# Two graph layers on one core: where the first layer turns, masks and scales the adjacency

### What is the reference?

```python
# layer 0: attention with an additive bias and a mask
Wh = (x @ W).reshape(n, H, 64)
e = leaky_relu(e_i[:, None, :] + e_j[None, :, :], 0.2) + adj[:, :, None]
e = where(adj == 0, -inf, e)
out = einsum('ijh,jhd->ihd', softmax(e, axis=1), Wh)
x = layernorm(x + elu(out))
# layer 1: attention with logits that adj scales
logits = where(adj != 0, adj * (x @ H_v)[None, :], lowest)
x = layernorm(x + softmax(logits, axis=1) @ x)
```

### What was edited?

adj now reaches layer 0 in the windows that layer 1 already used: 16 row blocks of 32 targets, with the sources in four quarters of 2048 on 32 partitions each. GpSimd both makes the mask and adds it, for a pair of chunks at a time (128x1024). VectorE transposes the pair in 32x32 blocks into PSUM (two buffers of two chunks). ScalarE exponentiates there in place, with one bias for all rows and with the sums of the exponentials as a second output. The second load of adj and its row maxima in layer 0 are gone; the bias starts from the maximum of the first 512 rows, and once per superblock it is raised where the sums say so, over a small transfer. x, a and the store of a follow the new order of sources, and the checks between the layers compare with that order.

```diff
 def project(...):
-                    sp.dma_start(X[:, k, :, :],
-                                 x[bass.ds((u * U + k * XB) * P, XB * P), :].rearrange("(t p) d -> p t d", p=P)
-                                 ).then_inc(x_loaded[k], 16)
+                    for q in range(parts):
+                        rows = P // parts
+                        sp.dma_start(X[q * rows:(q + 1) * rows, k, :, :],
+                                     x[bass.ds((u * U + k * XB) * rows + q * QW, XB * rows), :].rearrange("(t p) d -> p t d", p=rows)
+                                     ).then_inc(x_loaded[k], 16)
...
 def fast_layer0(...):
-        gT = [ctx.enter_context(nc.psum_tensor(f"l0_gT{i}", [P, SUP], F32)) for i in range(RING)]
+        gT = [ctx.enter_context(nc.psum_tensor(f"l0_gT{i}", [P, 2, SUP], F32)) for i in range(2)]
...
+            def load(s, k):
+                gate(sp, turned, s * PAIRS + WP * (k - RING + 1), sp_passed)
+                load_window(sp, R, adj, (s + k // NW) * SUP, k % NW, R.loaded0)
+            def spread_top(s):
+                gate(sp, top_made, s + 1, sp_passed)
+                sp.dma_start(sh.top_dram.rearrange("o p -> p o"), top[:, :]).then_inc(top_stored, 16)
+                gate(sp, top_stored, s * 16 + 16, sp_passed)
+                sp.dma_start(tops[:, :], sh.top_dram.to_broadcast([P, P])).then_inc(tops_loaded, 16)
...
 # VectorE
+            def turn(s, g):
+                need(dve, hidden, s * PAIRS + (g + 1))
+                need(dve, w_made, s * T + 2 * (g - 1))
+                dve.transpose(gT[g % 2][:, :, :].rearrange("p h (b i) -> p b h i", b=WB),
+                              win[:, g // WP % RING, :, g % WP * 64:(g % WP + 1) * 64].rearrange("p b (h i) -> p b h i", h=2)
+                              ).then_inc(turned, 1)
             def weigh(s, c):
                 need(dve, at_act, s * T + (c + 1))
                 need(dve, at_pool, s * T + (c + 1))
-                need(dve, gt_made, s * T + (c + 1))
+                need(dve, exp_made, s * PAIRS + (c // 2 + 1))
...
-            def hide_zeros(s, g, it):
...
-            def row_max(s, m):
...
-            def finish_max(s, parts):
...
+            def take_top(s):
+                need(dve, exp_made, s * PAIRS + TOP_AT + 1)
+                dve.reduce_max(top[:, :], F.sums[:, :], AX.X).then_inc(top_made, 1)
+            def grow(s):
+                need(dve, tops_loaded, s * 16 + 16)
+                dve.reduce_max(grown[:, :], tops[:, :], AX.X)
+                dve.drain()
+                dve.tensor_scalar(grown[:, :], grown[:, :], 1.0, None, ALU.max).then_inc(grown_made, 1)
...
 # GpSimd
-            def hide_add(s, g, it):
...
+            def mask(s, g):
+                if g % WP == 0:
+                    k = g // WP
+                    gate(pool, window_loaded[k % RING], s * (NW // RING * 16 * Q) + 16 * Q * (k // RING + 1), pool_passed)
+                part = win[:, g // WP % RING, :, g % WP * 64:(g % WP + 1) * 64]
+                pool.tensor_scalar(hide[:, g % 2, :, :], part, 0.0, HIDDEN, ALU.is_equal, ALU.mult)
+                pool.drain()
+                pool.tensor_tensor(out=part, in0=part, in1=hide[:, g % 2, :, :], op=ALU.add).then_inc(hidden, 1)
...
                     outer(s, c)
-                    g = (c + 2) // CG + 1
-                    if c % 2 == 0 and not (last and g >= NGR):
-                        hide_add(s, g, (c + 2) % CG // 2)
+                    g = c // 2 + AHEAD
+                    if c % 2 == 0 and g < PAIRS:
+                        mask(s, g)
+                    elif c % 2 == 0 and not last:
+                        mask(s + 1, g - PAIRS)
...
 # ScalarE
-            def exponentiate(s, g, it):
...
+            def exponentiate(s, g):
+                need(act, turned, s * PAIRS + (g + 1))
+                if g == TOP_AT + 1:
+                    need(act, top_made, s + 1)
+                act.activation(gT[g % 2][:, :, :], gT[g % 2][:, :, :], ACT.Exp, bias=nm[:, 0:1], scale=1.0,
+                               accum_out=F.sums[:, g:g + 1]).then_inc(exp_made, 1)
+            def raise_max(s):
+                need(act, grown_made, s + 1)
+                act.activation(log_grown[:, :], grown[:, :], ACT.Ln)
+                act.drain()
+                act.activation(nm[:, :], log_grown[:, :], ACT.Identity, bias=nm[:, 0:1], scale=-1.0)
                 act.drain()
...
 # TensorE
-            def turn(s, c):
-                if c % CG == 0:
-                    need(pe, g_made, s * (NGR * IT) + (c // CG + 1) * IT)
-                need(pe, w_made, s * T + (c - RING + 1))
-                for it in range(IT):
-                    last = pe.transpose(gT[c % RING][:, it * P:(it + 1) * P],
-                                        G[:, c // CG % RING, it, (c % CG) * P:(c % CG + 1) * P], sh.ident[:, :])
-                last.then_inc(gt_made, 1)
...
                 for c in range(T):
-                    turn_ahead(s, c + 3, last)
```

More of the change, by code:

```diff
@@ L39, in __init__ @@
         self.sq = sb("sq", [P, 4, T // 4])
-        self.low = sb("low", [P, IT])
         self.neg_bound = sb("neg_bound", [P, 1])
@@ L44, in __init__ @@
         self.e_dram = nc.dram_tensor("e_dram", [H, N], F32, kind="Internal").ap()
+        self.top_dram = nc.dram_tensor("top_dram", [1, P], F32, kind="Internal").ap()
         self.a_dram = nc.dram_tensor("a_dram", [H, N], F32, kind="Internal").ap()
@@ L112, in project @@
 def project(nc, sh, V, x, path, adj=None, first_max=None):
+    parts = 1 if adj is None else Q
     U = 8
@@ L154, in _ @@
             for k in range(2):
-                sp.wait_ge(x_loaded[k], 16 * T // U)
+                sp.wait_ge(x_loaded[k], 16 * parts * T // U)
         @block.tensor
@@ L162, in transpose_x @@
                 if b % XB == 0:
-                    pe.wait_ge(x_loaded[b // XB], u * 16 + 16)
+                    pe.wait_ge(x_loaded[b // XB], u * (16 * parts) + 16 * parts)
                 pe.wait_ge(xt_copied, u * U + (b + 1))
@@ L506 @@
 IT = SUP // P
-CG = 8
-NGR = T // CG
 RING = 4
-MXQ = 1024
-NMX = IT * (N // MXQ)
 Q = 4
@@ L537, in gate, with load_window @@
         need(eng, sem, value)
[L540 to L547, removed]
+def load_window(sp, R, adj, row, w, loaded):
     for q in range(Q):
@@ L551, in load_window @@
                      adj[bass.ds(row, SUP), q * QW + w * WJ:q * QW + (w + 1) * WJ].rearrange("(b i) j -> i b j", i=32)
-                     ).then_inc(R.window_loaded[w % RING], 16)
+                     ).then_inc(loaded[w % RING], 16)
 def factors(nc, sh, F, R, V, adj):
@@ L559, in sem @@
             return ctx.enter_context(nc.semaphore(name))
-        part_max = ctx.enter_context(nc.sbuf_tensor("f_part_max", [P, H], F32))
-        emax = ctx.enter_context(nc.sbuf_tensor("f_emax", [P, H], F32))
+        part_max = ctx.enter_context(nc.sbuf_tensor("f_part_max", [P, H + 1], F32))
+        emax = ctx.enter_context(nc.sbuf_tensor("f_emax", [P, H + 1], F32))
         rows = ctx.enter_context(nc.sbuf_tensor("f_rows", [T, H, P], F32))
@@ L577, in _ @@
         def _(dve):
-            dve.tensor_reduce(part_max[:, :], sh.E[:, :, H:2 * H].rearrange("p t h -> p h t"), AX.X, ALU.max).then_inc(part_made, 1)
+            dve.tensor_reduce(part_max[:, 0:H], sh.E[:, :, H:2 * H].rearrange("p t h -> p h t"), AX.X, ALU.max)
+            dve.tensor_reduce(part_max[:, H:H + 1], F.first_max[:, :, :].rearrange("p u t -> p (u t)"), AX.X, ALU.max)
+            dve.drain().then_inc(part_made, 1)
             dve.wait_ge(emax_made, 1)
-            over = emax[:, :].unsqueeze(1).to_broadcast([P, T, H])
+            dve.tensor_scalar(F.nm[:, :], emax[:, H:H + 1], 0.0, -1.0, ALU.max, ALU.mult)
+            over = emax[:, 0:H].unsqueeze(1).to_broadcast([P, T, H])
             dve.tensor_tensor(out=F.t[:, :, :], in0=sh.E[:, :, H:2 * H], in1=over, op=ALU.subtract)
@@ L609, in _ @@
         def _(sp):
-            load_adj_group(sp, R, adj, 0, 0)
+            load_window(sp, R, adj, 0, 0, R.loaded0)
             sp.wait_ge(rows_copied, 1)
-            sp.dma_start(sh.a_dram.rearrange("h (t p) -> t h p", p=P), rows[:, :, :]).then_inc(rows_stored, 16)
-            sp.wait_ge(rows_stored, 16)
+            for h in range(H):
+                sp.dma_start(sh.a_dram[h, :].rearrange("(q t i) -> t q i", q=Q, i=32),
+                             rows[:, h, :].rearrange("t (q i) -> t q i", q=Q)).then_inc(rows_stored, 16)
+            sp.wait_ge(rows_stored, 16 * H)
 class AdjRing:
     def __init__(self, nc, ctx):
-        G = ctx.enter_context(nc.sbuf_tensor("adj_ring", [P, RING * IT * CG * P], F32))
-        self.G = G[:, :].rearrange("p (r t j) -> p r t j", r=RING, t=IT)
+        G = ctx.enter_context(nc.sbuf_tensor("adj_ring", [P, RING * WB * WJ], F32))
         self.win = G[:, :].rearrange("p (r b j) -> p r b j", r=RING, b=WB)
-        self.group_loaded = [ctx.enter_context(nc.semaphore(f"group_loaded{i}")) for i in range(RING)]
```

(157 more changed lines are left out.)

8 lines of the change are left out of this document (removed).

### What does the profiler show before the change?

One profiled execution on the slowest core, in us unless ns is written; L12 is line 12 of the kernel. 1 busy time (PEld: TensorE's weight loads), 2 busy tenths in 40 slices (PEclk: granted clock), 3 DMA queues, 4 the chain that ended last, 5 costly groups with the idle time before them and its releaser, 6 DMA issues. The chain is left out here.

```text
span 5743.0 us, 87810 instructions
## 1 busy us (share of the span) xinstructions
PE 5456.3 (95%) x29264; PEld 2735.3 (48%) x29264; DVE 4651.5 (81%) x3988; ACT 3451.9 (60%) x5003; POOL 2413.2 (42%) x2448
## 2 busy tenths in 40 slices
PE   5899999999999999999999999985999999999998
PEld 4233223232232322322323223324888888888887
DVE  5889889898898898988989889764777777777775
ACT  2667667676676766766767667752444444444443
POOL 1656566565565665655656556550000000000000
PEclk8899999999999999999999999997999999999999
DMA  5544444444444444444444444229988888888883
GB/s 194 190 151 165 149 151 164 151 153 159 151 163 149 147 169 138 173 140 152 163 151 149 164 155 163 89 52 159 184 159 162 164 159 162 165 161 159 162 165 72
DMA packets 476492, 879.51 MB, mean 153 GB/s; under 512 B 24768, under 2 KB 336704, under 8 KB 475968
## 3 DMA queue, kind: packets, MB, share of 16 engines
q1 hardware_dynamic: 475968, 873.07, 57.5%
HBM read 856.03 MB, written 16.91 MB: 152 GB/s over the span
## 5 line engine op out<-in xcount | busy, mean ns | idle before, releaser
L924 ACT ACTIVATE l_W<-l_ab,fac_t 128x512 f32<-128x512 f32 x3072 | 1995.0, 712 | 1079.8 <-PE l_den L1013 1023.9
L761 DVE SCALAR_TENSOR_TENSOR l_W<-l_W,l_gT 128x2048 f32<-128x2048 f32 x1024 | 2325.9, 2278 | 66.9 <-POOL l_W L851 41.4
L1011 PE MATMUL l_acc<-l_W,V 128*64 128x512 f32 x8192 | 2009.1, 612 | 69.4 <-DVE l_W L761 69.2
L1272 PE MATMUL l_acc<-l_x,l_w 128*128 128x257 f32 x8192 | 1782.0, 380 | 66.1 <-DMA l_x<-x_dram 57.3
L1272 PEld LDWEIGHTS l_acc<-l_x,l_w 128*128 128x128 f32 x8192 | 1556.7, 190 | 291.3 <-issue 59.5
L1238 ACT ACTIVATE l_w<-l_at,neg_bound,sq 128x512 f32<-128x512 f32 x1024 | 777.2, 806 | 1009.2 <-PE l_acc L1272 978.4
L851 POOL TENSOR_SCALAR l_W<-l_ab,fac_t 128x512 f32<-128x512 f32 x1024 | 775.1, 757 | 1397.6 <-PE l_den L1013 1269.5
L857 POOL TENSOR_TENSOR adj_ring<-adj_ring,l_hide 128x1024 f32<-128x1024 f32 x512 | 1236.7, 2415 | 5.4 <-DVE l_hide L769 5.4
L1013 PE MATMUL l_den<-l_W,fac_z 128*32 128x512 f32 x8192 | 1094.4, 606 | 0.0
L1176 DVE SCALAR_TENSOR_TENSOR l_w<-l_at,l_w 128x1024 f32<-128x1024 f32 x512 | 623.6, 1218 | 481.6 <-ACT l_w L1238 481.6
L1011 PEld LDWEIGHTS l_acc<-l_W,V 128*64 128x64 f32 x8192 | 500.8, 137 | 842.2 <-issue 751.9
(11 more groups left out here) (93 smaller groups left out, 988.0 us busy)
## 6 DMA issues: line engine op xcount, KB each, us to landing
adj_ring<-in_adj_dram SPq DMA_DIRECT2D x128, 2048.0 KB, 7.8
adj_ring<-in_adj_dram SPq DMA_DIRECT2D x512, 512.0 KB, 9.0
l_mx_in<-in_adj_dram SPq DMA_DIRECT2D x480, 512.0 KB, 3.7
f_first<-in_adj_dram SPq DMA_DIRECT2D x32, 512.0 KB, 4.6
l_ab<-a_dram SPq DMA_DIRECT2D x64, 256.0 KB, 5.2
f_x_in<-in_x_dram SPq DMA_DIRECT2D x16, 512.0 KB, 5.2
E<-in_x_dram SPq DMA_DIRECT2D x64, 128.0 KB, 3.2
x_dram<-l_y SPq DMA_DIRECT2D x64, 128.0 KB, 3.6
```

The source lines that it names most:

```text
L761: dve.scalar_tensor_tensor(out=w, in0=w, scalar=1.0, in1=gT[c % RING][:, :].unsqueeze(1).to_broadcast([P, H, SUP]), op0=ALU.max, op1=ALU.m ...
L924: last = act.activation(W[:, c % RING, h, :], ab[:, h, :], ACT.Copy, scale=F.t[:, c, h:h + 1])
L1011: pe.matmul(acc[h // 2][half, :], V[:, c, h, :], W[:, c % RING, h, :], start=(c == 0), stop=(c == T - 1))
L1272: mm = pe.matmul(acc[b][it][:, 0:D + 1], w[:, g % RING, h * SUP + it * P:h * SUP + (it + 1) * P], X1[:, c, :], start=(c == 0), stop=(c == ...
```

### How long did it take before?

| | us |
|---|---|
| median of three runs | 5746.53 |
| the profiled execution's own time | 5744.64 |
| its span | 5743.0 |
| PE busy, whole span | 5456.3 (95%) |
| DVE busy | 4651.5 (81%) |
| ACT busy | 3451.9 (60%) |
| POOL busy | 2413.2 (42%) |
| 500 to 3900 us (3400 us, layer 0): PE, DVE busy | 3259.52, 2975.71 |
| the same stretch: ACT, POOL busy | 2357.47, 2050.71 |

### Did it help?

Slower: a run takes 12.3% more time than it did.

The changed kernel takes 6451.81 us (median of four runs, 6449.68 to 6461.32), against 5746.34 us for the kernel before: a ratio of 1.123, with a 95% interval from 1.1211 to 1.125. It is 705 us slower.

A forecast was written before the change was run, and what follows sets the result against it. It took TensorE as pacing layer 0 before, and three engines within 6% after (GpSimd 195, VectorE 194, TensorE 184 us a superblock). At 203 us, 16 savings of 18 us less 8 us gave 5465 us, between 5360 and 5660.

The forecast's parts named there:

- the estimate of GpSimd's new work: Layer 0, GpSimd: the added comparison takes 1.3 us for 1024 columns, 42 us a superblock.
- the prediction's own terms for GpSimd: Layer 0 superblock: 42 + 77 + 48 us for comparison, addition, outer products, about 17 end work, 6 drains, 5 waiting.
- The strongest way to the other side: Layer 0, GpSimd: comparison costs 2.4 us like the addition, superblock about 231 us, kernel near 5915 us; slower had chance 0.13.
- What TensorE gives back: Layer 0, TensorE: without its gT transposes, 0.58 us a chunk, its floor falls from 3.45 to 2.87 us.
- VectorE's prices: Layer 0, VectorE: block transpose 1.234 us a pair, weighing 2.278 us; with end work, 194 us a superblock.
- The length of a superblock: Layer 0: 64 chunks at 3.45 us make 221 us before the change; 203 us forecast after.
- the forecast saving of 18 us a superblock: Layer 0: each of 16 superblocks becomes 18 us shorter, 288 us in all.
- perhaps 8 us: Extra loads at the start and checks before layer 1 together cost about 8 us; layer 1 itself is unchanged.

### Why was the prediction wrong?

**The main cause: a comparison with zero takes GpSimd 3.64 us for 128x1024, and that made GpSimd set the pace.** The step that failed was the estimate of GpSimd's new work: "Its tensor_scalar takes 0.407 us for 256 columns and 0.753 us for 512, so I estimate 1.3 us for 1024". The rows behind these figures are of products and additions with scalars, and the size was carried over to another operation with the same instruction name. For a product and an addition the estimate was high enough: with these in place of the comparison, over the same operands, the pass took 1049 ns. With is_equal and the product behind it, it took 3637 ns; with is_equal alone, 2778 ns; and 3639 ns when its input lay in one piece. So GpSimd's superblock (512 target rows, 64 chunks of sources) held 116 us of comparisons where 42 were forecast. These with 76 us of additions and 44 of outer products fill 236 of the 270 us of the stretch from 2200 to 2470 us, and a superblock took 273.7 us instead of the forecast 203. The mechanism of the sum was right: the prediction's own terms for GpSimd, 195 us in all, come to 269 us with 116 in the place of 42.

That this one term accounts for the outcome is shown from two sides. With only the comparison put back on VectorE, where it takes 804 ns, and all the rest of the change kept, the kernel took 5556.95 us: 895 us less than the changed kernel and 191 less than the one before (5747.60 us beside it). With the comparison replaced by a product and an addition, which leaves the zeros unmasked, the kernel took 5485.24 us, 20 us from the 5465 that the prediction forecast.

The Trainium skill, page "GPSIMD Engine Reference", section "Engine selection", calls work with one input on GpSimd roughly line-rate. This case agrees for a product and an addition (1049 ns for 1024 columns) and not for a comparison (2778 ns alone), and the measurement decides. The same page of the Trainium skill, section "Performance pitfalls for Q7 kernels", gives 2.03 cycles an element, before unrolling, for bodies of such kernels that compare and select; at the 1.2 GHz of the section "Specifications" of that page of the Trainium skill I estimate 1.7 us for 1024 from it. The 2778 ns of the comparison alone are longer than that, too.

**The strongest way to the other side had the right cause, at too small a size.** The prediction named it, a comparison as dear as the addition (2.4 us, so 5915 us), and gave slower a chance of 0.13. The comparison turned out dearer than the addition, 3.64 against 2.37 us.

**What TensorE gives back was right.** The prediction took 2.87 us for a chunk without the transposes. In the timeline of the changed kernel, where TensorE's matmuls wait for nothing, the products of three chunks start 2.87 and 2.86 us apart:

```profile
2202.36 1.94 PE L993 MATMUL l_acc<-l_W,V 128*64 128x512 f32 x8
...
2205.23 1.94 PE L993 MATMUL l_acc<-l_W,V 128*64 128x512 f32 x8
...
2208.09 1.94 PE L993 MATMUL l_acc<-l_W,V 128*64 128x512 f32 x8
```

**VectorE's prices were right.** The transpose into PSUM takes 1.259 us, against 1.234 into SBUF, and the weighing 2.276 us against 2.278. Of its superblock, forecast at 194 us, the kernel with the product had 191 us busy (2200 to 2413.4 us).

**The length of a superblock was off, and its difference was not.** A spacing of 3.45 us, taken in a steady stretch, times 64 gives 221 us; the denominators' copies are 231.2 us apart. Stalls at a superblock's ends are not in that spacing: in the timeline of the kernel before, products start at 2008.17, 2018.90 and 2024.43 us where a superblock ends, 10.73 and 5.53 us apart. The forecast for after was short by as much: 203 us, where the kernel with the product in place of the comparison took 213.4. So the forecast saving of 18 us a superblock was what that kernel showed (17.8). That its total came so near has some luck in it: up to the first copy of denominators it was 38.9 us shorter than the kernel before, which is more than one superblock's saving, and behind the last copy 43.0 us longer, where the prediction added 8 us for both together.

**TensorE's clock followed.** The mean granted clock was 0.89 of full speed from 500 to 4500 us, with TensorE busy 75% of the time; it was 0.98 from 500 to 3700 us before, with 97%. With only GpSimd's operation changed, to the product, it was 0.95 from 500 to 3700 us, and with the comparison back on VectorE 0.97. So the clock went up when GpSimd's pass became shorter. TensorE waited 915 us for weighed chunks in the slow stretch, so it had time to spare there; that the lower clock cost little by itself is argued from this, and was not tried alone.

**The prediction took layer 1 as unchanged and missed 41.5 us there.** It allowed "perhaps 8 us", for the loads at the start and the checks. From its first finished row block to its last, layer 1 took 1665.5 us before and 1707.0 after, though its code is the same but for the semaphores of its windows; the last section has what the traces show of it.

### What carries over to other kernels?

A duration belongs to an operation, not to an instruction name: before a comparison, a selection or any other operation moves to GpSimd, find a row of that operation on that engine, and where there is none, let the range reach beyond the dearest row of that engine at this size: here the pass took 1.5 times what the addition took. An engine that idles for half of the time can still be the wrong place: its new work per iteration has to be added up against the slowest engine's, and here a single pass took 116 us where a superblock had taken 231. When a change has several parts, the one that makes an engine the slowest can hide a gain in the others; putting that part back alone showed 191 us here, against the kernel before.

### What did the runs show of the hardware that was not expected?

GpSimd's price depends much on the operation: for 128x1024 f32 with scalars 1049 ns for product and addition, 2778 ns for is_equal, 3637 ns for is_equal and a product. The same pass as the last takes VectorE 804 ns. Not every operation other than a product or a sum is dear: GpSimd's rows with min and max took 400 ns for 128x256 in the changed kernel, the one with an addition and a product 403.

Layer 1 took 41.5 us longer with the same code. The waits of TensorE in layer 1 of the changed kernel, 4727 to 6451 us:

```profile
PE l_acc L1275 <- issue: 30.0, 5, 6.1
```

and one of these in its timeline:

```profile
5060.15 140.09 PE L1275 MATMUL l_acc<-l_x,l_w 128*128 128x257 f32 x632 [6.09 <-issue]
```

Five times TensorE stood for about 6 us without waiting for anything that the waits name, 30.0 us in all. Behind the first of these stands the granted clock was 0.50 and 0.53 of full speed for 6 us, where it had been 1.00, and then 1.00 again. In those 6 us TensorE issued 16 matmuls; at the rate ahead of the stand (65 in 14 us) I estimate 27, so about 2.5 us were lost to the clock there. If the other four are like it, stands and clock together make about 42 us, close to the difference. The kernel before has no such idle time of its matmuls in layer 1; in layer 0 both kernels have some (44.2 us in 13 places before, 63.1 in 10 after). All four variants of the changed kernel that were run have five of them, 29.8 to 30.4 us in total, whatever engine compared.

What they share with the changed kernel, apart from its windows, is a shorter program ahead of layer 1 on TensorE. The traces point to the loading of code. In each of the changed kernel's five stands a transfer of the DMA queue that the profile calls "q8 instruction" starts 3.2 to 3.4 us ahead of the matmul that ends it. A second such queue, q14, made 25 transfers in 1100 us of layer 1 before, and none in 1100 us of it after or in any of the four variants. That TensorE waits there for its program, and that the position of the loop in the program decides it, is read from this and not shown: no run here moves the loop alone.
